# Eight-core fused block: first transfers split into pieces, separate PSUM banks for the feed-forward's second pair, new instruction orders

## The chip, the cores and the metric

The kernel runs as one program on all 8 cores of a Trainium2 chip. The cores share nothing; each has four of the 32 sequences. The time is device microseconds from launch to the end of the slowest core, so the slowest core alone decides. Engines: PE (matmul; PEld is its weight load), DVE (vector), ACT (scalar, activations), POOL (GpSimd), SP (here only the queue that issues DMAs). Each engine runs its own list of instructions strictly in the written order and waits at semaphores.

## The reference, cut to what matters

Per sequence: 128 tokens x 256 features `x`, and a context of the same shape.

```
x = x + tanh(g_xattn[0]) * A0(layernorm(x), ctx, ctx)   # 8 heads of 32, no projections, softmax
x = x + tanh(g_ffn[0])   * F0(layernorm(x))             # Win 256->64, per channel 16 relu units, Wout 64->256
x = x + tanh(g_xattn[1]) * A1(layernorm(x), ctx)        # 16 heads of 64: w_q, w_kv, w_out, gamma, beta, gate
x = x + tanh(g_ffn[1])   * F1(layernorm(x))             # 32 experts of 128, top 8 of 4 groups, 2 shared experts
```

In F0 `s = xn @ Win + bin`, `h = relu(s[..., None] * W1 + b1)`, `g = sum(h * W2) + b2`, `out = g @ Wout + bout`.

## The kernel before, in words

A core handles NB = 4 blocks b of 128 tokens (its four sequences), in two pairs p. Products that need full precision are done in three passes (`three_passes`, L63): both operands are split into a high part (written by ACT, rounded to fp32r) and a low part (POOL or DVE: value minus high), and high*high, low*high, high*low are added in PSUM. The order of the work on each engine is written out by hand at the end of `build` (SP from L1262, POOL from L1284, DVE from L1353, ACT from L1516, PE from L1648). There is no planner; an instruction whose semaphore isn't there yet holds everything behind it on its engine.

Stages, as PE passes through them:

- **A0**, blocks 0 to 3. DVE computes mean and variance of a block (`moments`, L164 to L166), POOL the inverse deviation (`inverse_deviation`, L175, L178), DVE the normalised block (`apply`, L184). PE turns it (`transposed`, L420, needs the identity matrix `ident`), DVE copies it (`queries`, L478), PE makes the scores (L437) against keys that ACT or POOL has masked from the transposed context (`mask_keys`, L531; `mask_keys_pool`, L554), DVE takes maxima (L483), ACT exponentials (L544), PE turns the probabilities (L453), ACT and DVE copy them (L516), PE multiplies by the context (`values`, L463), turns the result back (L471), DVE scales it and adds it to x (L505, L523).
- **Projections** for A1, 26 units that `fill(pe, i)` makes in PSUM banks 6 and 7 in turn and `copy` carries off (ACT the even, DVE the odd ones): units 0 to 3 and 8 to 11 the keys of pair 0 and 1, 4 to 7, 12, 13, 15, 16 the values, 14 and 21 (kind X) the turned, normalised input of A1 of pair 0 and 1 (L300), 17 to 20 and 22 to 25 the queries. Unit i waits until unit i-2 is copied away. They are spread between the steps of A0 and F0. After X, ACT applies gamma and beta and splits (`copy_input`, L373, L377), DVE makes the low part (`low_input`, L381), and only then can a Q unit start. The weights come in four chunks (key, value, query, out); ACT makes each quarter's high part (`w.high`, L234), POOL the low part (`w.low`, L239). `w.load(3)` (out) waits for the value chunk's low parts, `w.load(2)` (query) for the key chunk's, as they reuse the raw buffers.
- **F0**, per pair: PE `transposed` (L599), ACT `copy_input` (L625), PE `first_product` (L609), then eight pairs of ACT `hidden` (L638, writes relu to one of two banks) and DVE `second_sums` (L649, L652, adds it to g, one after the other), PE `last_product` (L617), DVE `residual` (L659). Then come `norm2` (moments, POOL, apply) and unit X.
- **A1**, eight steps of 8 heads: scores (L712), maxima (L772), exponentials (L810), division (L780), transposes (L724), values (L743), output projection. Then the router and **34 experts**, three passes each; from about 113 us to 253 us of the trace PE does nothing else.

Input transfers are all issued by SP, one queue: `block0` (identity, mask rows, gates, x of pair 0, transposed context of pair 0: 580 KB), `block1` (the same for pair 1, 512 KB), then halves of 512 KB of the value and key weights in turn, the constants `pack_b` (607 KB) after the first two halves, and `ctx` (512 KB) last.

PSUM banks of F0: input turned in 3 and 3, first product in 2 and 3, last product in 2 and 3 (pair 0, pair 1), relu results of both pairs in banks 0 and 1.

## Time and profile before

| | us |
|---|---|
| median of 3 runs | 262.03 (261.91 to 262.22) |
| the profiled execution | 262.59 |
| span of its slowest core (core 2) | 260.7 |
| spans of all cores | 257.2 to 260.7 |
| PE busy, core 2 | 240.9 (92%) |
| DVE, ACT, POOL busy | 181.3, 147.0, 122.3 |

The span runs from a core's first instruction to its last; the profiled execution has 1.9 us outside it. In the rows, times count from the span's start. A row of the timeline merges neighbouring instructions of one line; its bracket is the idle time before it and what ended that.

### The profile page before, as it was taken

How to read it: one execution, taken by the hardware profiler on the slowest of the kernel's cores; microseconds unless marked ns; L12 is line 12 of the kernel's file. 1: busy time of each engine (PE TensorE's matmuls, PEld its weight loads, DVE VectorE, ACT ScalarE, POOL GpSimd, SP SyncE). 2: the span in 40 equal slices, each digit the busy share in tenths (PEclk: the TensorE clock that was granted, in tenths of full speed). 3: DMA queues.
4: the chain of work that ended last, by engine and by line, in shares of the span. 5: the costliest groups of instructions: out<-in, count | busy, mean ns of one | idle time of the engine just before them, and what ended most of it. 6: DMA issues, size and time to landing. Idle time of an engine off the chain costs nothing.

```text
span 260.7 us, 4792 instructions; the slowest of 8 cores (257.2 to 260.7 us)
## 1 busy us (share of the span) xinstructions
PE 240.9 (92%) x1680; PEld 208.5 (80%) x1680; DVE 181.3 (70%) x384; ACT 147.0 (56%) x389; POOL 122.3 (47%) x114
## 2 busy tenths in 40 slices
PE   0499999959699999999999999999999999999994
PEld 0277778849698988899888888888888888888893
DVE  0665669776678999737958486776867667686765
ACT  1588878754499989536327453535445353443422
POOL 0596765935100029544868935444353544535202
PEclk9999999989999999999999999999999999999999
DMA  6961340000040002301123331323324132330002
GB/s 148 308 213 25 140 162 4 0 0 3 18 167 0 3 0 64 122 3 60 60 63 120 124 116 66 121 73 112 93 91 119 62 121 77 107 106 17 0 0 80
DMA packets 6934, 20.64 MB, mean 79 GB/s; under 512 B 768, under 2 KB 1280, under 8 KB 6656
## 3 DMA queue, kind: packets, MB, share of 16 engines
q1 hardware_dynamic: 6624, 20.09, 24.2%
q8 instruction: 13, 0.21, 0.4%
q10 hardware_dynamic: 288, 0.26, 0.3%
q14 instruction: 9, 0.07, 0.1%
HBM read 19.83 MB, written 0.52 MB: 78 GB/s over the span
## 4 chain that ended last, share of the span: by engine, by line
PE 84%; DVE 6%; DMA 3%; POOL 2%; issue 2%; ACT 1%; DVEq 1%; POOLq 0%
PE banks L65 22%; PE banks L67 21%; PE banks L66 21%; PE banks L743 3%; PE banks L310 3%; PE banks L712 3%; PE banks L724 3%; DMA block<-in_block 3%; PE banks L437 2%; DVE x_normed L184 1%; POOL attn_w_low L239 1%; POOL n_rstd L178 1%; DVE block L1158 1%; PE banks L453 1%; PE banks L420 1%
## 5 line engine op out<-in xcount | busy, mean ns | idle before, releaser
L1117 POOL TENSOR_TENSOR w_low<-w_raw,w_high 128x768 fp32r<-128x768 f32 x34 | 64.6, 1900 | 52.7 <-ACT w_high L1091 52.7
L1106 ACT ACTIVATE gu_high<-gu 128x512 fp32r<-128x512 f32 (+1 forms) x35 | 21.6, 619 | 71.1 <-PE banks L67 63.4
L1158 DVE SCALAR_TENSOR_TENSOR block<-banks,combine,block 128x256 f32<-128x256 f32 x130 | 54.0, 477 | 1.5 <-PE banks L67 1.5
L67 PE MATMUL banks<-hT_low,w_high 128*128 128x512 f32 (+1 forms) x144 | 54.9, 381 | 0.0
L66 PE MATMUL banks<-hT_high,w_low 128*128 128x512 f32 (+1 forms) x144 | 54.6, 379 | 0.0
L65 PE MATMUL banks<-hT_high,w_high 128*128 128x512 f32 (+1 forms) x144 | 54.4, 378 | 0.0
L1127 DVE TENSOR_TENSOR gu<-silu,banks 128x512 f32<-128x512 f32 x34 | 23.4, 689 | 37.0 <-ACT silu L1098 36.9
L65 PE MATMUL banks<-w_high,gu_high 128*128 128x256 f32 x136 | 38.1, 280 | 0.5 <-DVE block L1158 0.5
L66 PE MATMUL banks<-w_high,gu_low 128*128 128x256 f32 x136 | 37.8, 278 | 0.0
L67 PE MATMUL banks<-w_low,gu_high 128*128 128x256 f32 x136 | 37.7, 278 | 0.0
L67 PEld LDWEIGHTS banks<-hT_low,w_high 128*128 128x128 f32 x144 | 27.1, 188 | 4.8
L66 PEld LDWEIGHTS banks<-hT_high,w_low 128*128 128x128 f32 x144 | 27.0, 188 | 4.3
L65 PEld LDWEIGHTS banks<-hT_high,w_high 128*128 128x128 f32 x144 | 27.0, 188 | 4.1
L1091 ACT ACTIVATE w_high<-w_raw 128x768 fp32r<-128x768 f32 x34 | 28.6, 840 | 0.0
L65 PEld LDWEIGHTS banks<-w_high,gu_high 128*128 128x128 f32 x136 | 25.5, 188 | 2.0 <-DVE gu_low L1137 0.7
L66 PEld LDWEIGHTS banks<-w_high,gu_low 128*128 128x128 f32 x136 | 25.7, 189 | 1.3
L239 POOL TENSOR_TENSOR attn_w_low<-attn_w_raw,attn_w_high 128x512 fp32r<-128x512 f32 x16 | 20.6, 1299 | 11.3 <-ACT attn_w_high L234 11.2
L67 PEld LDWEIGHTS banks<-w_low,gu_high 128*128 128x128 f32 x136 | 25.6, 188 | 0.0
L810 ACT ACTIVATE probs<-banks,a_minus_max 128x128 f32<-128x128 f32 x64 | 23.1, 428 | 0.6 <-DVE a_minus_max L772 0.6
L175 POOL TENSOR_TENSOR n_veps<-n_mv,eps 128x1 f32<-128x1 f32 x12 | 2.4, 196 | 43.0 <-DVE n_mv L166 42.9
L1098 ACT ACTIVATE silu<-banks 128x512 f32<-128x512 f32 x34 | 20.3, 597 | 1.8 <-PE banks L67 1.8
L1137 DVE TENSOR_TENSOR gu_low<-gu,gu_high 128x512 fp32r<-128x512 f32 (+1 forms) x27 | 17.8, 663 | 0.0
(150 smaller groups left out, 474.1 us busy)
## 6 DMA issues: line engine op xcount, KB each, us to landing
w_raw<-in_experts SPq DMA_DIRECT2D x34, 384.0 KB, 3.0
attn_w_raw<-in_attn_kv SPq DMA_DIRECT2D x4, 512.0 KB, 11.2
attn_w_raw<-in_attn_w SPq DMA_DIRECT2D x2, 1024.0 KB, 5.5
constants_b<-in_pack_b SPq DMA_DIRECT2D x1, 607.0 KB, 11.2
block<-in_block SPq DMA_DIRECT2D x1, 580.0 KB, 6.8
block<-in_block SPq DMA_DIRECT2D x1, 512.0 KB, 8.0
ctx<-in_ctx SPq DMA_DIRECT2D x1, 512.0 KB, 13.5
out_x<-block SPq DMA_DIRECT2D x2, 128.0 KB, 1.8
```

Of the source, the lines that this page charges most:

```text
L65: pe.matmul(out, ah, bh, start=first, stop=False)
L66: pe.matmul(out, al, bh, start=False, stop=False)
L67: return pe.matmul(out, ah, bl, start=False, stop=last)
L239: pool.tensor_tensor(self.l[c][:, at], self.raw[:, c % 2, at], self.h[c][:, at].bitcast(F32), ALU.subtract)\
L810: ins = act.activation(self.pr[:, par, hh, :], self.k.bank[2 * par + e][:, m * P:m * P + P], ACT.Exp, bias=self.nmax[:, par, e * 4 + m:e * ...
L1091: act.activation(self.wh[:, r, :], self.raw[:, e % RAW, :], ACT.Copy).then_inc(self.high_done, 1)
L1098: act.activation(self.silu[:, e % 2], self.BG[e % 2][:], ACT.Silu).then_inc(s["silu_done"], 1)
L1106: act.activation(self.gh[:, e % 2, t], self.gu[:, e % 2, t], ACT.Copy).then_inc(s["hi_done"], 1)
L1117: pool.tensor_tensor(self.wl[:, r, :], self.raw[:, e % RAW, :], self.wh[:, r, :].bitcast(F32), ALU.subtract)\
L1127: dve.tensor_tensor(self.gu[:, e % 2], self.silu[:, e % 2], self.BU[e % 2][:], ALU.mult)\
L1137: eng.tensor_tensor(self.gl[:, e % 2, t], self.gu[:, e % 2, t], self.gh[:, e % 2, t].bitcast(F32), ALU.subtract).then_inc(s["lo_done"], 1)
L1158: dve.scalar_tensor_tensor(xb, self.outputs(e, b), self.router.comb[:, b, e:e + 1], xb, ALU.mult, ALU.add)\
```

## The change

**Transfers.** `block0` and `block1` have a new column order and are loaded in five pieces. The projection's key weights come in quarters of 256 KB instead of halves, the context `ctx` in two halves, and `pack_b` last of the early loads. Each piece has a semaphore of its own, and each reader waits for its piece. Before, a reader of pair 0's x, of the identity or of the masks waited for all of `block0`.

**Masks.** ACT's `mask_keys` works block by block (two activations of 128x256 per block instead of two of 128x512 for the pair); the keys in `ctxT` lie by block.

**F0's banks.** Pair 1 gets turned input in bank 4, first product in bank 4, last product in bank 4, relu results in banks 5 and 3. Its waits on pair 0's steps go, its `transposed` waits for A0's last residual instead; A1's first two scores wait for steps of F0 that free banks 0 to 3, and A1's first transposes (banks 4, 5) for F0's last residual.

**Orders.** All five lists are permuted, no instruction is added or dropped in them apart from those named.

```diff
-PACK_A = {"ident": P, "head_rows": 2, "gates": 5, "unused": 1}
+BLOCK0 = {"head_rows": 2, "gates": 5, "unused": 1, "x0": D, "ident": P, "ctxT0": D, "ctxT1": D, "x1": D}
+BLOCK1 = {"x2": D, "x3": D, "ctxT2": D, "ctxT3": D}
+PIECES = {"x0": (0, "head_rows", "x0"), "ctxT0": (0, "ident", "ctxT0"), "b1": (0, "ctxT1", "x1"),
+          "x23": (1, "x2", "x3"), "ctxT23": (1, "ctxT2", "ctxT3")}
...
     def moments(self, dve, b):
         if self.source is None:
-            dve.wait_ge(self.k.block_loaded[b // 2], 16)
+            dve.wait_ge(self.k.x_loaded[b], 16)
...
     def context_high(self, act, p):
-        act.wait_ge(self.k.block_loaded[p], 16)
+        for b in (2 * p, 2 * p + 1):
+            act.wait_ge(self.k.ctxT_loaded[b], 16)
...
-        self.BX, self.BS, self.BOUT = (k.bank[3], k.bank[3]), (k.bank[2], k.bank[3]), (k.bank[2], k.bank[3])
-        self.h = [k.bank[i][:, 0:2 * P] for i in range(2)]
+        self.BX, self.BS, self.BOUT = (k.bank[3], k.bank[4]), (k.bank[2], k.bank[4]), (k.bank[2], k.bank[4])
+        self.h = [[k.bank[i][:, 0:2 * P] for i in pair] for pair in ((0, 1), (5, 3))]
...
         if p == 1:
-            pe.wait_ge(s["xt_copied"], 1)
+            pe.wait_ge(self.a0.sem["added"], NB)
...
         if j >= 2:
             act.wait_ge(s["g_step"][p], j - 1)
-        elif p == 1:
-            act.wait_ge(s["g_step"][0], self.HALF - 1 + j)
...
         elif u == 0:
-            pe.wait_ge(self.ffn.sem["o_added"], NB)
+            pe.wait_ge(self.ffn.sem["g_step"][0], self.ffn.HALF)
+        else:
+            pe.wait_ge(self.ffn.sem["o_added"], NB // 2)
+            pe.wait_ge(self.ffn.sem["g_step"][1], self.ffn.HALF)
...
         def _(sp):
-            k.load_block(sp, 0)
-            k.load_block(sp, 1)
+            k.load_piece(sp, 'b1')
+            k.load_piece(sp, 'x0')
+            k.load_piece(sp, 'ctxT0')
+            k.load_piece(sp, 'x23')
+            w.load_keys(sp, 0)
+            w.load_keys(sp, 1)
+            w.load_keys(sp, 2)
+            k.load_piece(sp, 'ctxT23')
             w.load_half(sp, 1, 0)
-            w.load_half(sp, 0, 0)
+            w.load_keys(sp, 3)
+            w.load_half(sp, 1, 1)
+            k.load_context(sp, 1)
+            k.load_context(sp, 0)
             k.load_more_constants(sp)
-            w.load_half(sp, 1, 1)
-            w.load_half(sp, 0, 1)
-            k.load_context(sp)
...
             w.low(pool, 0, 1)
+            k.gate_biases(pool)
+            w.low(pool, 0, 2)
+            w.low(pool, 0, 3)
+            norm1.inverse_deviation(pool, 0)
+            norm1.inverse_deviation(pool, 1)
+            ffn.add_bias(pool, 0)
             ffn.hidden_biases(pool)
...
             norm2.moments(dve, 0)
             norm2.moments(dve, 1)
-            proj.copy(dve, False, 11)
+            ffn.second_sums(dve, 1, 0)
+            ffn.second_sums(dve, 1, 1)
+            ffn.second_sums(dve, 1, 2)
             norm2.apply(dve, 0)
             norm2.apply(dve, 1)
-            ffn.second_sums(dve, 1, 0)
-            ffn.second_sums(dve, 1, 1)
             proj.copy(dve, False, 13)
-            ffn.second_sums(dve, 1, 2)
-            proj.low_input(dve, 0)
-            proj.copy(dve, False, 15)
             ffn.second_sums(dve, 1, 3)
             ffn.second_sums(dve, 1, 4)
+            proj.copy(dve, False, 15)
+            proj.low_input(dve, 0)
             ffn.second_sums(dve, 1, 5)
...
             a0.transposed(pe, 0)
+            a0.transposed(pe, 1)
             a0.scores(pe, 0, 0)
-            a0.transposed(pe, 1)
             a0.scores(pe, 0, 1)
...
             proj.fill(pe, 11)
+            ffn.transposed(pe, 1)
             ffn.last_product(pe, 0)
-            ffn.transposed(pe, 1)
+            ffn.first_product(pe, 1)
             proj.fill(pe, 12)
-            ffn.first_product(pe, 1)
             proj.fill(pe, 13)
             proj.fill(pe, 14)
             proj.fill(pe, 15)
             proj.fill(pe, 16)
             proj.fill(pe, 17)
+            ffn.last_product(pe, 1)
             proj.fill(pe, 18)
-            ffn.last_product(pe, 1)
             proj.fill(pe, 19)
...
             a1.scores(pe, 2)
+            proj.fill(pe, 24)
             a1.transposed_probs(pe, 0)
-            proj.fill(pe, 24)
...
             ex.gate_and_up(pe, 2)
             ex.down(pe, 0)
             ex.gate_and_up(pe, 3)
+            ex.gate_and_up(pe, 4)
             ex.down(pe, 1)
-            ex.gate_and_up(pe, 4)
+            ex.down(pe, 2)
             ex.gate_and_up(pe, 5)
-            ex.down(pe, 2)
             ex.down(pe, 3)
```

On ACT, F0's hidden steps of pair 1 follow `copy_input(1)` directly, with the weight splits that stood ahead of them moved between and behind them; the expert splits `weights_high` 0 and 1 move later into A1.

## Rows read from the trace of the kernel before

**Rows 1.** Page, first part: busy us, share of the span, instructions.
```profile
PE 240.9 (92%) x1680; PEld 208.5 (80%) x1680; DVE 181.3 (70%) x384; ACT 147.0 (56%) x389; POOL 122.3 (47%) x114
```

**Rows 2.** Table of the cores: span and mean granted PE clock.
```profile
core 0: 259.6 us, clock 0.999
core 1: 257.2 us, clock 1.000
core 2: 260.7 us, clock 0.993
```

**Rows 3.** Timeline, first moments on DVE, cores 0, 1 and 2 (start, us, ...).
```profile
6.01 0.43 DVE L164 BATCH_NORM_STATS2 n_stats<-block 128x6 f32<-128x256 f32 x1 [6.01 <-DMA block<-in_block]
...
4.40 0.43 DVE L164 BATCH_NORM_STATS2 n_stats<-block 128x6 f32<-128x256 f32 x1 [4.40 <-DMA block<-in_block]
...
7.51 0.43 DVE L164 BATCH_NORM_STATS2 n_stats<-block 128x6 f32<-128x256 f32 x1 [7.51 <-DMA block<-in_block]
```

**Rows 4.** Windows, core 2: stretch, length, busy us by engine, granted clock, DMA.
```profile
16.60:51.50 34.90, 34.18 (x258) 26.89 (x258) 23.66 (x57) 27.84 (x88) 24.99 (x33) 1.00 0.19 70
...
55.80:60.20 4.40, 4.38 (x12) 3.46 (x13) 2.74 (x6) 2.94 (x6) 1.89 (x2) 0.61 0.00 0
60.20:66.90 6.70, 6.70 (x54) 6.49 (x52) 4.39 (x11) 2.08 (x4) 2.70 (x6) 1.00 0.01 2
...
72.00:253.30 181.30, 181.30 (x1268) 161.49 (x1269) 132.21 (x276) 99.81 (x254) 81.05 (x54) 1.00 0.23 74
```

**Rows 5.** Windows, core 2: from before the first byte to the landing of `block0`.
```profile
2.00:7.50 5.50, 0.00 (x0) 0.00 (x0) 0.00 (x0) 0.00 (x1) 0.00 (x0) 1.00 0.94 228
```

**Rows 6.** Timeline, start of the work, core 2: PE, DVE.
```profile
9.78 0.66 PE L420 MATMUL banks<-block,x_normed 128*128 128x128 f32 x2 [9.78 <-DVE x_normed L184]
...
11.04 1.23 PE L437 MATMUL banks<-qT,a_qT 64*128 64x256 f32 x4 [0.61 <-DVE a_qT L478]
...
10.81 0.40 DVE L184 TENSOR_SCALAR x_normed<-block,n_mv,n_rstd 128x256 f32<-128x256 f32 x1
```

**Rows 7.** Timeline, around the first unit X, core 2: PE, DVE, ACT.
```profile
54.24 0.63 PE L300 MATMUL banks<-block,x_normed 128*128 128x128 f32 x4 [1.67 <-DVE x_normed L184]
...
55.82 0.51 PE L65 MATMUL banks<-attn_w_high,ctxT_high 128*128 128x512 f32 x1 [0.95 <-DVE v L358]
...
51.45 2.65 DVE L184 TENSOR_SCALAR x_normed<-block,n_mv,n_rstd 128x256 f32<-128x256 f32 x2 [0.59 <-POOL n_rstd L178]
...
54.02 0.53 DVE L649 TENSOR_SCALAR f_g<-banks,constants_b 128x256 f32<-128x256 f32 x1
...
51.09 0.99 ACT L638 ACTIVATE banks<-banks,f_b,constants_b 128x256 f32<-128x256 f32 x2
...
51.38 2.57 POOL L239 TENSOR_TENSOR attn_w_low<-attn_w_raw,attn_w_high 128x512 fp32r<-128x512 f32 x2
```

**Rows 8.** Timeline, around the second unit X, core 2.
```profile
63.15 1.03 PE L617 MATMUL banks<-constants_b,f_g 128*128 128x256 f32 x4
...
68.23 0.63 PE L300 MATMUL banks<-block,x_normed 128*128 128x128 f32 x4 [1.19 <-DVE x_normed L184]
...
71.97 0.36 PE L65 MATMUL banks<-xT_high,attn_w_high 128*128 128x256 f32 x1 [1.12 <-DVE xT_low L381]
```

**Rows 9.** Timeline, core 1: the first projection unit and both units X.
```profile
10.91 3.78 PE L310 MATMUL banks<-block,attn_w_raw 128*128 128x256 f32 x8
...
52.27 0.63 PE L300 MATMUL banks<-block,x_normed 128*128 128x128 f32 x4 [1.63 <-DVE x_normed L184]
...
64.67 0.63 PE L300 MATMUL banks<-block,x_normed 128*128 128x128 f32 x4 [1.19 <-DVE x_normed L184]
```

**Rows 10.** Timeline, core 2: the first projection unit.
```profile
13.97 2.76 PE L310 MATMUL banks<-block,attn_w_raw 128*128 128x256 f32 x8
```

**Rows 11.** Page, last part: DMA issues, KB each, median us to landing.
```profile
attn_w_raw<-in_attn_w SPq DMA_DIRECT2D x2, 1024.0 KB, 5.5
...
ctx<-in_ctx SPq DMA_DIRECT2D x1, 512.0 KB, 13.5
```

More of the change, by code:

```diff
@@ L76, in __init__ @@
         self.bank = [self.two_banks[i // 2][:, i % 2 * BANK:i % 2 * BANK + BANK] for i in range(8)]
-        self.blocks = [sb("block0", [P, PACK_A_WIDTH + 4 * D]), sb("block1", [P, 4 * D])]
-        self.pack_a = self.blocks[0][:, 0:PACK_A_WIDTH]
+        self.blocks = [sb("block0", [P, sum(BLOCK0.values())]), sb("block1", [P, sum(BLOCK1.values())])]
         self.pack_b = sb("constants_b", [P, sum(PACK_B.values())])
@@ L199, in __init__ @@
         self.loaded = [sem(f"attn_w_loaded{i}") for i in range(2)]
-        self.half_loaded = [[sem(f"attn_{n}_loaded{i}") for i in range(2)] for n in ("key", "value")]
+        self.key_loaded = [sem(f"attn_key_quarter_loaded{q}") for q in range(QUARTERS)]
+        self.half_loaded = [None, [sem(f"attn_value_loaded{i}") for i in range(2)]]
         self.high_done, self.low_done = ([sem(f"attn_w_{n}_done{c}") for c in range(4)] for n in ("high", "low"))
@@ L304, in fill @@
         if kind == "K" and p == 0:
-            pe.wait_ge(k.block_loaded[0], 16)
-            pe.wait_ge(w.half_loaded[w.KEY][n // 2], 16)
+            for b in range(2):
+                pe.wait_ge(k.ctxT_loaded[b], 16)
+            pe.wait_ge(w.key_loaded[n], 16)
             raw = w.raw[:, 0, w.quarter(n)].rearrange("p (k n) -> p k n", k=K2)
@@ L1438, in _ @@
             a1.maxima(dve, 1)
+            proj.copy(dve, False, 23)
             a1.normalised(dve, 0)
-            proj.copy(dve, False, 23)
             a1.maxima(dve, 2)
+            a1.normalised(dve, 1)
             a1.copy_probs0(dve, 0)
-            a1.normalised(dve, 1)
             a1.maxima(dve, 3)
@@ L1467, in _ @@
             a1.normalised(dve, 6)
+            router.shared_weights(dve)
             a1.low_output(dve, 4)
-            a1.residual(dve, 1)
             a1.copy_probs0(dve, 6)
@@ L1659, in _ @@
             a0.scores(pe, 1, 1)
+            proj.fill(pe, 2)
+            a0.values(pe, 0)
             a0.scores(pe, 2, 0)
-            a0.values(pe, 0)
-            proj.fill(pe, 2)
+            a0.scores(pe, 2, 1)
             a0.turned_back(pe, 0)
             proj.fill(pe, 3)
-            a0.scores(pe, 2, 1)
             a0.transposed_probs(pe, 1, 0)
@@ L1804, in layouts @@
         "x": f["x"],
-        "block0": np.concatenate([constants, x[:, 0], ctxT[:, 0]], axis=2),
-        "block1": np.concatenate([x[:, 1], ctxT[:, 1]], axis=2),
+        "block0": np.concatenate([block0[n] for n in BLOCK0], axis=2),
+        "block1": np.concatenate([block1[n] for n in BLOCK1], axis=2),
         "ctx": f["ctx_1024"].reshape(CORES, NB, P, D).transpose(0, 2, 1, 3).reshape(CORES, P, NB * D),
```

273 lines of the change are left out of this document (140 added, 133 removed).

## The prediction

> **What bounds the kernel now.** I read the page's engine shares first, then the cores, then windows by stage, then the idle rows of PE. PE is busy for 240.9 us of 260.7 [rows 1], so a gain has to come out of the 20 us in which it isn't, or from its slow clock. The windows [rows 4] say where these are. From 72.0 to 253.3 us PE is busy throughout (181.30 of 181.30): there is nothing to win there, and what is won earlier arrives at the end whole. From 16.6 to 51.5 it lacks 0.7 us. What is left is three places:
>
> - the start: PE's first matmul is at 9.78 [rows 6], released by the first normalised block, and that by the landing of `block0` at 7.51 [rows 3];
> - 51.5 to 60.2 around the first unit X: PE idles 1.67 and 0.95 us [rows 7], and then works at a granted clock of 0.61 on average, partly at the lower of its two levels;
> - 66.9 to 72.0 around the second X: 1.19 and 1.12 us idle [rows 8].
>
> The cores show that the start counts fully. Span minus first moments is 253.6, 252.8 and 253.2 us on cores 0, 1, 2 [rows 2, 3], while the landing varies from 4.4 to 7.5. The slowest core is the one whose `block0` lands last.
>
> The price of the slow clock comes from two cores. From unit X to unit X it is 68.23 - 54.24 = 13.99 us on core 2 [rows 7, 8] and 64.67 - 52.27 = 12.40 on core 1 [rows 9]: 1.59 us. But core 1 spends 3.78 us in its first projection unit against 2.76 on core 2 [rows 9, 10], slow clock too. So a core without the late drop isn't the whole 1.59 us ahead.
>
> **Start, transfers.** Before, everything waits for the 580 KB of `block0`. Now `b1` (256 KB), `x0` (132 KB) and `ctxT0` (192 KB) come in this order, the same bytes. Moments of block 0 need the first 388 KB, two thirds. Data flows from about 2.3 us; in 5.5 us the queue moved 228 GB/s, 1.25 MB [rows 5], twice `block0`. So `block0` waited for its slowest engine, not for the total. If that engine works in order, x0 lands at 2.3 + 0.67 x 5.2 = 5.8 instead of 7.5, and `ctxT0` with the identity at about 7.6, plus a few tenths for two more issues and shorter rows: 7.9. From first moments to the first matmul is 9.78 - 7.51 = 2.27, so PE could start at 8.1, just after the identity. That is 1.7 us. Now both blocks are turned before the first scores, and the second block is normalised only after `queries(0)` (before, at 10.81 [rows 6]): the scores wait about 0.4 us more than the 0.61 of before, and maxima come after. I take 1.2 us. Bounds: 0 if `ctxT0` is late by as much as x0 is early, or slightly below zero (0.3 us) if small rows slow the queue; 1.7 above.
>
> Behind the start, ACT is no later: masks need `ctxT0` (two activations per block, half as long each), key quarters lie ahead of the values in the queue. The value weights land later, by 768 KB of the queue or some 3 us, and the low part of value quarter 3 is made behind six other POOL jobs; I place it 0.7 us ahead of unit 4. Also tight is the query weight load: it waits for the last key low part and takes 5.5 us [rows 11], and now ACT wants it ahead of `hidden(0,1)`. I find 0.3 us of room. I charge 0.3 us for such small waits of PE in 16 to 48 us, between 0 and 1.5.
>
> **Middle, first X.** Why does PE wait 1.67 us there? `norm2.apply` of two blocks takes 2.65 us, from 51.45 [rows 7], though one takes 0.4 alone [rows 6]; POOL's two low parts run in exactly that time (51.38, 2.57 us). Behind it DVE does F0's sum at 54.02, while its hidden step began at 51.09: nearly 3 us in which pair 1 stands still for DVE's order. Then `copy(13)` is late too, hence 0.95 us. The new bank assignment as such gives nothing: `hidden(1,0)` at 51.09 came long after pair 0's last sum. The order does. PE makes `first_product(1)` one unit (1.4 us) earlier and before unit 12, ACT goes straight to `hidden(1,0..2)`, DVE does three sums, then the applies. By my working with the row durations, moments of norm2 end about 2 us after `last_product(0)` as before, the sums (0.5 us each) fill POOL's 0.9 us, the applies end at 52.4 on the old clock less 1.0, and PE comes to X about 0.9 us before that. Copy 13 stands directly behind the applies, so the second gap of 0.95 goes. Gain 1.67 + 0.95 - 0.9 = 1.7. Bounds: 0 (both gaps come back, in other places) and 2.6.
>
> **Clock.** With PE idle for 0.9 instead of 2.6 us there, I expect it to stay at full clock. On core 2 that is worth 1.59, but the slowest core will then be one like core 0, whose start was slow: 259.6 against 260.7 [rows 2]. So 1.1 us. Bounds 0 and 1.6.
>
> **Middle, second X.** Now PE reaches it earlier by the above, and PE alone doesn't decide: the chain hidden, sums, last product, residual, norm2, X must be earlier as well. Its eight sums begin nearly 3 us earlier, and `last_product(1)` stands one unit ahead. On DVE copy 17 now stands behind the last sums. I find last product at about 57.5 (before 63.15 [rows 8], 1.1 to 1.6 of that clock), residuals 0.9, two moments 1.2, POOL 0.9, applies 0.7: x ready at 62.5, just when PE has done units 18 to 20 (four units and a last product take the 6.7 us of rows 4). So the 1.19 us go. The 1.12 us behind the first two scores stay at about 1.0, since `maxima(0)` (1.2 us) still stands ahead of `low_input(1)` on DVE. Gain 1.3. Bounds 0 and 2.3.
>
> **A1, router, experts: 0.** PE is full [rows 4]; a permutation can only add waits. The two expert splits of 0.8 us that move out of its densest part leave it more room, and unit 24 ahead of the first transposes covers a division. In the experts' start `down(2)` comes 2.8 us earlier in PE's list and needs the routing, which DVE now finishes ahead of `add(1)` (1.7 us); I find it ready 2 us ahead. Bounds: -0.5 to +1.5 (slower).
>
> **Sum**, against the profiled execution: 262.6 - 1.2 + 0.3 - 1.7 - 1.1 - 1.3 = 257.6. It stands 0.56 above the median of 262.03, so the forecast is **257.0 us**.
>
> **A rule weighed.** The Trainium skill (SBUF — State Buffer, Who interferes with whom) says that a vector `tensor_scalar` in its two-port mode and a GpSimd operation shut each other out for a whole instruction, whichever starts first. The 2.65 us beside POOL's 2.57 us [rows 7] agree; the first rival below works out what it would do here.
>
> **Rivals.**
>
> *The applies still collide with POOL.* Place: `norm2.apply(0..1)`, and the applies of norm0 for blocks 2 and 3, beside which POOL now does both masks. Two applies took 2.65 instead of 0.75 us. For: the new POOL list has its low part for query quarter 3 right behind norm2's inverse deviation. Against: ACT's high part for it comes only after three hidden steps; I place the low part 0.1 us behind the start of the second apply, and the sum takes no collision. One collision costs 1.0 us at X, and the longer idle time brings the slow clock back (1.1 of the sum): 257.0 + 2.1 = 259.1.
>
> *The start gains nothing.* The identity is in the third piece, and if the slowest engine isn't in order, or the other core of the pair gets its data first, PE starts at 9.8 as before: 258.2 us, inside the range.
>
> *Slower: the constants.* `pack_b` is now the last of 4.3 MB. On POOL `gate_biases` waits for it, behind which stand the key low parts of quarters 2 and 3; behind these the query weight load (5.5 us), ACT's high part of it, and all of `hidden(0,1)` onward. POOL gets there at 27.4 us by my working, and the last early transfer of before landed at 5.1 + 13.5 = 18.6 [rows 11]. From 27.7 on each microsecond of lateness costs one; to eat up the 5.0 us gained it has to land after 32.7. With 14 us of delay needed and the same bytes, this is unlikely; it ends at 262.6 or more.
>
> *The change doesn't do what it says*: the order moves the waits elsewhere. PE stays idle in the middle as before, in smaller pieces and at full clock. Start and clock alone: 262.0 - 1.2 - 1.1 + 0.3 = 260.0.
>
> **Numbers.** The forecast with its own spread (255.5 to 258.6, the unpaid start included) 0.62; applies collide 0.14; waits moved 0.12; constants or another wait of that size 0.08; the rest 0.04 is a gain beyond 7 us, where more of the idle time closes. All bounds at their best give 262.0 - 1.7 - 2.6 - 1.6 - 2.3 = 253.8. The range 254.8 to 260.4 leaves out both tails. This kernel's measurement can tell about 0.2% (0.5 us) from no change. Faster 0.88, within 0.2% 0.04, slower 0.08.
>
> **What would show it.** Right: first moments on the slowest core near 5.8 and first matmul near 8.1; one gap ahead of L300 of at most 1 us at the first X and none at the second; no window under full clock between 50 and 60 us; `norm2.apply` pairs at 0.75 us; last product of pair 1 five microseconds earlier; about 181 us from the first A1 query unit behind the second X to the end, as now (253.3 - 72.0). Wrong: `x0` landing at 7 us or later; a POOL wait for `pack_b`; ACT waiting for the query weights; new idle rows of PE behind 72 us, above all at A1's transposes and values or at `down(1)` and `down(2)`.

## The result, and the profile after

The changed kernel takes **258.96 us** (median of 4, 257.76 to 260.93) against 262.12 for the kernel before, timed beside it (261.91 to 262.57): ratio 0.988, interval 0.9849 to 0.9911. A second timing of it gave 258.85 (258.23 to 259.29) against 262.28: 0.9875, interval 0.9857 to 0.9892. The forecast was 257.0, range 254.8 to 260.4. The time is in the range, 2.0 us above the forecast, and above the band of 255.5 to 258.6 to which the prediction gave 0.62. The profiled execution (257.76) is the quickest of its four, and the others lie up to 3.2 us above it. The ratios and intervals leave out the few executions, of the kernel before too, in which cores ran at a granted clock of 0.8 to 0.9 and which took 270 to 294 us.

The table of the cores of the changed kernel: span and mean granted clock.

```profile
core 2: 255.1 us, clock 1.000
...
core 5: 255.2 us, clock 1.000
...
core 7: 255.6 us, clock 1.000
```

All eight end within 1.7 us in this execution, where they lay 3.5 apart before; in the slowest of the four they lie 4.5 apart (254.6 to 259.1). No core shows the 0.993 of [rows 2] any more. Page, first part (busy us, share of the span, instructions), slowest core, now core 7:

```profile
PE 240.7 (94%) x1680; PEld 208.3 (81%) x1680; DVE 179.3 (70%) x384; ACT 147.5 (58%) x391; POOL 120.7 (47%) x114
```

Against [rows 1] PE's 240.9 us are the same work. The span lost idle time only. Timeline of core 7, the start of DVE and the rows of PE with idle time in front of them up to 66.61, and a few beside them (line numbers have moved: L171 is the moments, L436 A0's transposes, L614 F0's input turned, L315 a unit X, L191 `apply`):

```profile
4.27 0.43 DVE L171 BATCH_NORM_STATS2 n_stats<-block 128x6 f32<-128x256 f32 x1 [4.27 <-DMA block<-in_block]
...
6.53 0.67 PE L436 MATMUL banks<-block,x_normed 128*128 128x128 f32 x2 [6.53 <-DMA block<-in_block]
8.04 0.69 PE L436 MATMUL banks<-block,x_normed 128*128 128x128 f32 x2 [0.84 <-DVE x_normed L191]
...
10.67 3.78 PE L326 MATMUL banks<-block,attn_w_raw 128*128 128x256 f32 x8
...
33.22 0.66 PE L614 MATMUL banks<-block,x_normed 128*128 128x128 f32 x4 [0.39 <-DVE x_normed L191]
34.66 1.10 PE L624 MATMUL banks<-a_qT,constants_b 128*128 128x256 f32 x4 [0.20 <-ACT a_qT L640]
40.02 0.64 PE L479 MATMUL banks<-probsT,ctx 128*32 128x128 f32 x16 [0.36 <-ACT probsT L532]
46.01 0.66 PE L614 MATMUL banks<-block,x_normed 128*128 128x128 f32 x4 [0.77 <-DVE x_normed L191]
52.10 0.63 PE L315 MATMUL banks<-block,x_normed 128*128 128x128 f32 x4 [0.80 <-DVE x_normed L191]
...
57.27 1.13 PE L632 MATMUL banks<-constants_b,f_g 128*128 128x256 f32 x4
...
62.79 0.63 PE L315 MATMUL banks<-block,x_normed 128*128 128x128 f32 x4
...
66.61 0.35 PE L67 MATMUL banks<-xT_high,attn_w_high 128*128 128x256 f32 x1 [1.11 <-DVE xT_low L397]
```

Read from the top: the first block's data is there at 4.27 where [rows 3] had 7.51, PE starts at 6.53 instead of 9.78 [rows 6], the 1.67 us in front of the first X [rows 7] are 0.80, the 1.19 in front of the second [rows 8] are gone, and the 1.12 behind the scores are still 1.11. New are the small waits at 33.22, 34.66 and 46.01; the 0.36 at 40.02 was 0.20 before (at 41.52), and the 0.84 at 8.04 stands in the place of the 0.61 in front of the first scores [rows 6]. The two applies of core 7, in its timeline:

```profile
51.23 0.73 DVE L191 TENSOR_SCALAR x_normed<-block,n_mv,n_rstd 128x256 f32<-128x256 f32 x2
...
51.84 1.29 POOL L253 TENSOR_TENSOR attn_w_low<-attn_w_raw,attn_w_high 128x512 fp32r<-128x512 f32 x1 [1.16 <-ACT attn_w_high L248]
```

POOL's next low part begins at 51.84, when the pair of applies, which ends at 51.96, is all but done. Three windows of core 7 (stretch, length, busy us of PE, PEld, DVE, ACT, POOL, granted clock, DMA):

```profile
49.00:52.90 3.90, 3.10 (x16) 2.25 (x15) 3.56 (x10) 3.19 (x8) 2.49 (x4) 1.00 0.00 0
52.90:54.40 1.50, 1.50 (x8) 1.20 (x8) 0.63 (x3) 1.47 (x3) 1.50 (x3) 1.00 0.00 0
...
66.70:248.00 181.30, 181.30 (x1266) 161.10 (x1267) 132.14 (x275) 99.81 (x254) 79.72 (x54) 1.00 0.24 75
```

The pair of applies takes 0.73 us instead of 2.65, the clock around the first X is 1.00 instead of 0.61 [rows 4, 7], and PE is again full for 181.30 us behind the second X.

Where the gain stands at each place, by the starts of PE's rows on the slowest cores (core 2 before: [rows 6 to 8]; F0's first turned input of before is the row below):

```profile
34.88 0.66 PE L599 MATMUL banks<-block,x_normed 128*128 128x128 f32 x4
```

| PE reaches | before, core 2 | after, core 7 | gain so far |
|---|---|---|---|
| first matmul | 9.78 | 6.53 | 3.25 |
| F0's first input | 34.88 | 33.22 | 1.66 |
| first X | 54.24 | 52.10 | 2.14 |
| second X | 68.23 | 62.79 | 5.44 |
| first query unit behind it | 71.97 | 66.61 | 5.36 |
| end of the span | 260.7 | 255.6 | 5.1 |

Half of the start's gain, 1.59 us, is gone at the second row. 1.02 us of that is the pace of the first projection unit: 3.78 us on core 7, 2.76 on core 2 [rows 10]. The rest is waits: 0.84 and 0.39 us, where before had the 0.61.

### The profile page after: what moved, and what is told of

It is laid out like the page before. It is cut to its first block, busy times and chain, and to the rows that moved or that the text cites. A ratio compares the mean times of both kernels' runs of the same rounds, so it can differ in the third digit from the quotient of the medians.

```text
span 255.6 us, 4804 instructions; the slowest of 8 cores (253.9 to 255.6 us)
## 1 busy us (share of the span) xinstructions
PE 240.7 (94%) x1680; PEld 208.3 (81%) x1680; DVE 179.3 (70%) x384; ACT 147.5 (58%) x391; POOL 120.7 (47%) x114
## 4 chain that ended last, share of the span: by engine, by line
PE 87%; DVE 5%; issue 2%; DMA 2%; ACT 1%; DVEq 1%; POOL 0%; SPq 0%; ACTq 0%
PE banks L67 23%; PE banks L69 22%; PE banks L68 22%; PE banks L326 4%; PE banks L763 3%; PE banks L729 3%; PE banks L744 3%; PE banks L453 2%; DMA block<-in_block 2%; DVE block L1178 1%; PE banks L469 1%; PE banks L436 1%; PE banks L632 1%; PE banks L479 1%; PE banks L886 1%
## 5 line engine op out<-in xcount | busy, mean ns | idle before, releaser
L1137 POOL TENSOR_TENSOR w_low<-w_raw,w_high 128x768 fp32r<-128x768 f32 x34 | 63.1, 1858 | 51.8 <-ACT w_high L1111 51.8
## 6 DMA issues: line engine op xcount, KB each, us to landing
attn_w_raw<-in_attn_kv SPq DMA_DIRECT2D x4, 256.0 KB, 7.8
block<-in_block SPq DMA_DIRECT2D x3, 256.0 KB, 6.4
ctx<-in_ctx SPq DMA_DIRECT2D x2, 256.0 KB, 9.8
```

Source lines behind the costliest of these rows:

```text
L1137: pool.tensor_tensor(self.wl[:, r, :], self.raw[:, e % RAW, :], self.wh[:, r, :].bitcast(F32), ALU.subtract)\
```

## The experiments

Each ratio is against the kernel before, timed beside it on the same chip. The runs are spread over three chips, so kernels timed on different ones are best compared by their ratios.

**1. The parts.** Two kernels, each with half of the change.

*Transfers only*: pieces, loads, block-wise masks as after; banks and all lists (but SP's) as before.

The edit against the changed kernel, on ACT; the other engines in the same way:

```diff
             w.context_high(act, 0)
             a0.mask_keys(act, 0)
             a0.mask_keys(act, 1)
-            w.high(act, 0, 0)
-            w.high(act, 0, 1)
+            w.context_high(act, 1)
+            w.high(act, 1, 0)
+            w.high(act, 1, 1)
...
-        self.BX, self.BS, self.BOUT = (k.bank[3], k.bank[4]), (k.bank[2], k.bank[4]), (k.bank[2], k.bank[4])
+        self.BX, self.BS, self.BOUT = (k.bank[3], k.bank[3]), (k.bank[2], k.bank[3]), (k.bank[2], k.bank[3])
```

> New pieces, new load order, masks block by block; all instruction lists and banks as before. Theory: PE starts by the first landings, some 2 us earlier on the slowest core, and everything behind keeps its gaps: both gaps at the first unit X (1.67 and 0.95 us), 1.19 and 1.12 at the second. Expected 260.3 us (-1.8), between 259.5 and 261.2. Rival (the lists need the old arrival order): the value weights arrive about 3 us later and ACT, which wants them before the first exponentials, waits; then no gain or slower, 262 or more.

264.33 us (262.88 to 266.05), ratio 1.0078 [1.0053, 1.0103]: **slower than before**. Timeline of core 6, its slowest, ACT and PE:

```profile
13.36 0.63 ACT L263 ACTIVATE ctxT_high<-block 128x512 fp32r<-128x512 f32 x1 [5.86 <-DMA block<-in_block]
...
15.53 1.15 ACT L248 ACTIVATE attn_w_high<-attn_w_raw 128x512 fp32r<-128x512 f32 x2 [1.54 <-DMA attn_w_raw<-in_attn_kv]
...
18.21 1.06 PE L453 MATMUL banks<-qT,a_qT 64*128 64x256 f32 x4 [3.43 <-ACT probs L559]
```

The old ACT list has `context_high(1)` in third place, behind pair 0's masks. Its data is now the eighth transfer and lands at 13.4 us; A0's exponentials stand behind it, and PE pays 3.43 us. The granted clock of this core is 0.50 from 18.5 to 21.5 us, just behind that wait. The outcome is the rival's, but its wait, the one for the value weights, is only 1.54 us of it.

*Transfers only, `context_high(1)` moved away*:

```diff
             a0.mask_keys(act, 1)
-            w.context_high(act, 1)
...
             ffn.copy_input(act, 0)
+            w.context_high(act, 1)
```

> The kernel with only the new transfers (264.3 us), and one instruction of ACT moved: the high part of pair 1's transposed context from third place to behind F0's input copy. In the trace ACT waits up to 5.9 us there for the eighth transfer. Theory: that wait was the whole loss; 260.3, between 259.7 and 261.2. Rival (also the value weights, which ACT splits ahead of the first exponentials and which now land 3 us later, hold it): ACT then waits for them instead, and it is 261.5 to 263.5.

265.74 us (264.62 to 266.33), ratio 1.0109 [1.0072, 1.0145]. The rival's wait is there: on core 0 ACT now waits 4.93 us for the value weights instead. The time is above the rival's 261.5 to 263.5 too; core 0, the slowest of the profile, also runs the experts at a slower pace (experiment 5, about 2 us), so not all of it is this wait.

```profile
13.29 1.15 ACT L248 ACTIVATE attn_w_high<-attn_w_raw 128x512 fp32r<-128x512 f32 x2 [4.93 <-DMA attn_w_raw<-in_attn_kv]
```

So the new order of transfers doesn't pay with the old lists, and taking one obstacle out of such a list uncovered the next.

*Orders only*: new lists and banks; transfers, SP's list and the readers' waits on whole blocks and halves as before.

```diff
-            k.load_piece(sp, 'b1')
-            k.load_piece(sp, 'x0')
-            k.load_piece(sp, 'ctxT0')
...
+            k.load_block(sp, 0)
+            k.load_block(sp, 1)
```

> The changed kernel with the transfers of before (two blocks, halves, constants in the middle), new lists and banks. Theory: gains of the middle only, 2.6 to 3.5 us, less than the slow clock where it returns: 259.5 us, between 258.8 and 260.5, landing of block0 6 to 7.5 us on the slowest core. Rival (the gain of the lists hangs on early keys): ACT waits for the key weights ahead of the first exponentials, and it is 261 or more.

260.51 us (259.29 to 260.75), ratio 0.993 [0.991, 0.995]. On that chip the change as a whole gave 258.85 (the second timing), so of its 3.4 us the orders alone bring 1.8 and the transfers, on top of the orders, 1.7 (1.4 by the ratios). That is 1 us less than expected of the orders. Idle rows of PE, core 5 (same kind of row, lines shifted by two):

```profile
10.33 0.69 PE L438 MATMUL banks<-block,x_normed 128*128 128x128 f32 x2 [0.84 <-DVE x_normed L193]
35.00 0.66 PE L616 MATMUL banks<-block,x_normed 128*128 128x128 f32 x4 [0.39 <-DVE x_normed L193]
...
41.79 0.64 PE L481 MATMUL banks<-probsT,ctx 128*32 128x128 f32 x16 [0.35 <-ACT probsT L534]
47.74 0.66 PE L616 MATMUL banks<-block,x_normed 128*128 128x128 f32 x4 [0.73 <-DVE x_normed L193]
```

The new small waits are here too, in the same places and sizes: they come with the orders, not with the transfers. ACT waits 2.11 us on this core for the key weights, the sign of the rival, but then another 0.58 for DVE in front of the first exponential, so this wait costs PE nothing. Cores 2, 3, 5 and 6, the slowest two of the profile among them, run the experts at the slower pace of experiment 5.

*The changed kernel itself, timed again* beside these, with no edit:

> The changed kernel once more, for its spread. Its four executions lay between 257.8 and 260.9 us, those of before between 261.9 and 262.6. My reading: from the first A1 query unit to the end nothing varies (181.3 us on every core), so the spread comes from the landing of the first pieces, 3.9 to 4.3 us in the one profile. Expected: median 258.5 to 259.5, executions up to 3 us apart, and a core that is late in the profile is late by its first landings. Rival: the spread sits in the middle (slow clock at one of the new waits); then spans differ at equal landings.

258.85 us, as told above. The 257.0 of the forecast doesn't come out here either. The reading that nothing varies behind the query unit fell: core 4, the slowest of this profile, takes 1.4 us longer there than the others (experiment 5). Core 0, whose third piece came last (first matmul at 7.84), is the second slowest.

**2. The banks.** The changed kernel with F0's second pair in the banks, and with the waits, of before.

```diff
-        self.h = [[k.bank[i][:, 0:2 * P] for i in pair] for pair in ((0, 1), (5, 3))]
+        self.h = [[k.bank[i][:, 0:2 * P] for i in pair] for pair in ((0, 1), (0, 1))]
...
         if p == 1:
-            pe.wait_ge(self.a0.sem["added"], NB)
+            pe.wait_ge(s["xt_copied"], 1)
...
         if j >= 2:
             act.wait_ge(s["g_step"][p], j - 1)
+        elif p == 1:
+            act.wait_ge(s["g_step"][0], self.HALF - 1 + j)
```

> The changed kernel with the feed-forward's second pair back in the banks of before and all waits that go with them. Theory: the first hidden step of pair 1 comes after pair 0's last sum anyway, so the time stays within 0.3 us of the changed kernel. Rival: in the new order pair 1's first product and hidden steps come so close to pair 0's last product that the shared banks bind: 0.5 to 1.5 us slower than the changed kernel, a new wait of ACT in hidden or of PE at A1's first scores.

258.42 us (257.84 to 259.0), ratio 0.9863 [0.9845, 0.988], against 0.9875 with the new banks. The intervals overlap: the new banks bring nothing that can be measured, as the prediction had it.

**3. The collision at the first X**, in the kernel before. One wait is added on POOL, so that its two low parts run behind the applies instead of beside them:

```diff
             norm2.inverse_deviation(pool, 0)
+            pool.wait_ge(norm2.xn_ready, 2)
             w.low(pool, 2, 3)
             w.low(pool, 3, 2)
```

> The kernel before with one wait added: POOL makes the low parts of query quarter 3 and out quarter 2 only after norm2 has been applied to pair 0. Theory (collision): the two applies take 0.75 us together instead of 2.65, the first unit X comes 1.7 us earlier, its idle time of 1.67 us goes, and with it the slow clock in half of the cores: 262.3 - 1.7 to 262.3 - 3.3, so 259.0 to 260.6. Rival (list order): the applies are late for DVE's order, not for POOL; then the second low part is late instead and the time stays at 262 or above.

259.78 us (259.42 to 261.11) against 262.71, ratio 0.9896 [0.9861, 0.9932]: the theory held, not the rival. Core 2, DVE, POOL and PE:

```profile
48.93 0.73 DVE L184 TENSOR_SCALAR x_normed<-block,n_mv,n_rstd 128x256 f32<-128x256 f32 x2 [0.60 <-POOL n_rstd L178]
...
49.75 2.53 POOL L239 TENSOR_TENSOR attn_w_low<-attn_w_raw,attn_w_high 128x512 fp32r<-128x512 f32 x2 [0.85 <-DVE x_normed L184]
...
51.39 0.51 PE L65 MATMUL banks<-attn_w_high,ctxT_high 128*128 128x512 f32 x1 [0.89 <-DVE v L358]
```

The applies take 0.73 instead of 2.65 us, PE's gap in front of the first X is gone, and from X to X it is 12.30 to 12.34 us on every core, so no core loses the 1.59 us of slow clock; before, cores 2, 4, 5 and 6 took 13.96 to 13.99. What the collision cost is shown: 2.7 us by the ratio, 2.9 by the times, with all that followed. One added wait is worth nearly as much as the whole change; beside all its orders without the transfers (0.993 [0.991, 0.995]) it looks better, but the intervals overlap.

**4. The start.** Two more orders of the first three transfers.

```diff
             k.load_piece(sp, 'b1')
-            k.load_piece(sp, 'x0')
             k.load_piece(sp, 'ctxT0')
+            k.load_piece(sp, 'x0')
```

> The changed kernel with the first three transfers in the order b1, ctxT0, x0: x of block 0 has all 580 KB ahead of or with it instead of 388. Theory (transfers of the queue come in order and the bytes ahead count, at the 200 GB/s or so at which 388 KB arrived 1.9 us after 2.3): x0 lands at 5.2 instead of 4.2 us, the first matmul at 7.4 instead of 6.5, and the time is 0.9 us above the changed kernel, 259.7. Rival A (an engine of the queue is late by itself, as the 4.4 to 7.5 us of the cores of before suggest, and the last piece meets it): x0 lands between 4.8 and 7.5 by the core, the slowest core loses 2 to 3 us, 261. Rival B (the start isn't on the path to the end, since other waits take it up before 33 us): first matmul later, F0's first input at the same time, 258.9.

260.97 us (260.56 to 261.17), ratio 0.9911 [0.9877, 0.9945], against 0.9875 to 0.988 for the changed kernel. First moments, cores 3 and 7:

```profile
7.50 0.43 DVE L171 BATCH_NORM_STATS2 n_stats<-block 128x6 f32<-128x256 f32 x1 [7.50 <-DMA block<-in_block]
...
4.63 0.43 DVE L171 BATCH_NORM_STATS2 n_stats<-block 128x6 f32<-128x256 f32 x1 [4.63 <-DMA block<-in_block]
```

The same bytes ahead, and 4.63 to 7.50 us by the core, the spread of `block0` in [rows 3] (4.40 to 7.51). As second transfer the same piece lands between 3.77 and 4.30 on all eight cores of the changed kernel, and between 3.7 and 5.0 in every profile of a kernel that has it there. So it isn't the bytes ahead at one rate: the first 388 KB come at a steadier time, the last of the first 580 up to 3 us later on one core than on another. That was rival A. PE's first matmul is 2.1 us later on the mean of the cores (8.55 against 6.41), F0's first input 2.2 us (34.51 against 32.30), so the start is on the path to there. Against the changed kernel's second timing (means of 6.95 and 32.99) it is 1.6 and 1.5 us. The ratio shows 0.3 to 0.4%, or 0.9 us, with intervals that overlap; how much of it reaches the end of the slowest core isn't settled by that.

In the changed kernel it is `ctxT0` with the identity that comes third. PE, core 0 of the second timing:

```profile
7.84 0.69 PE L436 MATMUL banks<-block,x_normed 128*128 128x128 f32 x2 [7.84 <-DMA block<-in_block]
```

Its normalised block had been ready since 6.3; it waited for the identity. The lateness has moved to a piece whose reader has 2 us of slack, and a part of it comes through on some cores in some executions.

*x0 first of all*, `b1` third:

```diff
-            k.load_piece(sp, 'b1')
             k.load_piece(sp, 'x0')
             k.load_piece(sp, 'ctxT0')
+            k.load_piece(sp, 'b1')
```

> The changed kernel with the first three transfers in the order x0, ctxT0, b1: only 132 KB ahead of the first moments and 324 KB ahead of the identity. Theory (bytes ahead count): x0 lands at about 3.0, the identity at 3.9, the first matmul is at 5.3 (2.27 us behind the moments), 1.2 us earlier; block 1 comes with 580 KB at 5.2, a microsecond later than now, so its input is turned at about 7.5 and the wait in front of it grows from 0.84 to about 1.5; the scores, which need both in PE's list, come about 0.4 us earlier: 258.5. Rival (the second block sets the scores): PE's first matmul is earlier and nothing else, the second input is turned 1 us later than now, and the time is 0.5 to 1 us above the changed kernel, 259.6.

260.11 us (259.74 to 260.95), ratio 0.9885 [0.9854, 0.9916]. Core 1:

```profile
3.66 0.43 DVE L171 BATCH_NORM_STATS2 n_stats<-block 128x6 f32<-128x256 f32 x1 [3.66 <-DMA block<-in_block]
...
7.55 0.43 DVE L171 BATCH_NORM_STATS2 n_stats<-block 128x6 f32<-128x256 f32 x1 [3.20 <-DMA block<-in_block]
...
8.15 0.38 DVE L191 TENSOR_SCALAR x_normed<-block,n_mv,n_rstd 128x256 f32<-128x256 f32 x1
```

Both expectations missed: x0 does land at 2.9 to 3.7 us, but the first matmul comes later than in the changed kernel, 7.46 to 8.68, since DVE's list has the moments of block 1 ahead of the first apply. DVE stands 3.20 us in front of `b1`. The time is the changed kernel's within the interval, though F0's first input is turned at 33.94 on the mean of the cores, 1.6 us later than in the first timing of the changed kernel and 1.0 later than in the second.

**5. The experts' start.** The changed kernel, from the experts' first products on with all four lists of before.

```diff
             ex.gate_and_up(pe, 3)
-            ex.gate_and_up(pe, 4)
             ex.down(pe, 1)
-            ex.down(pe, 2)
+            ex.gate_and_up(pe, 4)
             ex.gate_and_up(pe, 5)
+            ex.down(pe, 2)
```

> The changed kernel with the lists of before from the first expert products on (PE from gate_and_up(2), DVE from the first routing part, ACT from silus(0), POOL's order of low parts). In 7 of 32 cores of four kernels with the new lists an expert takes 4.17 us instead of 4.13 from about 131 us to the end, 1.4 us in all; in none of 16 cores with the old lists. Theory (the new expert start brings it): no such core, executions within 0.6 us of each other, median 258.2. Rival (chance, or the start of the span decides): one or two such cores again, spread and median as the changed kernel, 258.9.

**257.76 us** (257.0 to 258.07), ratio 0.9804 [0.9768, 0.9839]: 1.1 us under the changed kernel by the times, 1.9 by the ratios. Its executions spread over 1.1 us; the changed kernel's did over 3.2 in one timing and over 1.1 in the other, so the spread alone says little. From the first query unit behind the second X to the last matmul it takes 185.13 to 185.27 us on all cores; the changed kernel takes 185.5, or, on some cores, 186.9 (none in the profile of the result, core 4 in the second timing, cores 3 and 7 with the banks undone, cores 2, 3, 5 and 6 with the orders alone, three and four cores in the two runs of experiment 4). What differs on such a core is the pace of PE. Windows of the second timing, core 4 and then core 5:

```profile
131.50:249.00 117.50, 117.50 (x677) 103.06 (x676) 80.09 (x167) 53.53 (x84) 55.37 (x32) 1.00 0.28 85
...
131.50:249.00 117.50, 117.50 (x689) 103.74 (x689) 81.30 (x170) 52.94 (x84) 54.95 (x31) 1.00 0.28 85
```

PE has no idle time and a granted clock of 1.00 on both. ACT makes one `silu` for each expert; two of its rows that lie 25 experts apart, on core 4 and then on core 5:

```profile
139.01 0.60 ACT L1118 ACTIVATE silu<-banks 128x512 f32<-128x512 f32 x1
...
243.51 0.60 ACT L1118 ACTIVATE silu<-banks 128x512 f32<-128x512 f32 x1 [0.70 <-PE banks L69]
```

```profile
138.43 0.60 ACT L1118 ACTIVATE silu<-banks 128x512 f32<-128x512 f32 x1
...
241.76 0.60 ACT L1118 ACTIVATE silu<-banks 128x512 f32<-128x512 f32 x1 [0.68 <-PE banks L69]
```

104.50 us against 103.33: an expert takes 4.18 us on core 4 and 4.13 on core 5, the same from one expert to the next, which makes 1.4 us by the end.

It is not the experts' order alone that does it. With one wait more in the kernel before (experiment 3) cores 0, 2 and 4 took 186.7 to 187.3 us; so did cores 0, 2, 4 and 6 of the transfers with `context_high` late, which have the old lists. In all eight cores of the kernel before it was 185.2 to 185.8. So that no core of this run has the slower pace may be chance, and what selects the pace stays open. Shown is only the 0.3 us that every core gains.

*The same, with DVE's low part of A1's second input first:*

```diff
-            a1.maxima(dve, 0)
             proj.low_input(dve, 1)
+            a1.maxima(dve, 0)
```

> The changed kernel with two parts of its lists as before or turned: from the experts' first products on, all four lists as before the change, and on DVE the low part of A1's second input ahead of the first maxima of A1. Theory (the old experts' start lets every core take 185.2 us from the first query unit behind the second X to the last product, as in the run with the old experts' start alone, and the 1.11 us of PE in front of that query unit are DVE's order): the query unit comes 0.7 to 0.9 us earlier against the second X, 256.9 to 257.3 us in all, and no core at 186.7 us or more. Rival A (maxima pushed back make A1's exponentials and transposes late, the gap only moves): the unit comes earlier, but new idle time of PE behind it, and the time stays at 257.8. Rival B (the old experts' start had no part in the slower pace of some cores, it was chance that none showed it): one to four cores again need 186.7 to 187.3 us from that unit on, and the time is 258.5 to 259.

259.25 us against 263.0, ratio 0.9843 [0.9816, 0.9871]: 0.4% above the 0.9804 with the experts' start alone, with intervals that overlap. The traces are plainer: from the query unit to the last matmul every core takes 186.1 to 186.2 us, 0.9 more than there. Core 0, PE and DVE, and POOL beside it; then the same DVE row of the changed kernel, core 0:

```profile
65.65 0.36 PE L67 MATMUL banks<-xT_high,attn_w_high 128*128 128x256 f32 x1 [1.11 <-DVE xT_low L397]
69.64 1.16 PE L729 MATMUL banks<-kT,qT 64*128 64x128 f32 x16 [0.88 <-ACT probs L830]
...
64.52 0.99 DVE L397 TENSOR_TENSOR xT_low<-xT,xT_high 128x512 fp32r<-128x512 f32 x1 [2.82 <-ACT xT_high L393]
...
64.21 0.75 POOL L851 TENSOR_TENSOR x_plus_bias<-block,gated_bias 128x256 f32<-128x256 f32 x1
```

```profile
64.20 0.68 DVE L397 TENSOR_TENSOR xT_low<-xT,xT_high 128x512 fp32r<-128x512 f32 x1
```

Theory and rival A both expected the query unit earlier. It isn't: it starts 3.81 us behind X on core 0, against 3.82 in the changed kernel. The low part begins 0.3 us earlier against X, right behind ACT's high part, but now meets POOL's x_plus_bias and takes 0.99 instead of 0.68 us. And the maxima, 1 us later, open 0.88 us in front of A1's next scores, which is what every core lost. No core has the slower pace, against rival B. The Trainium skill (SBUF — State Buffer, Who interferes with whom) says that a vector instruction with both inputs in SBUF contends with a GpSimd instruction that reads SBUF; the 0.99 beside POOL against 0.68 agree.

**6. A warm start.** The changed kernel with 12 products of zeros on PE before its first real one.

```diff
+            dve.memset(k.pr[:, 0, 0, :], 0.0).then_inc(warm_set, 1)
...
+            pe.wait_ge(warm_set, 1)
+            for _ in range(12):
+                pe.matmul(k.bank[7][:, 0:P], k.pr[:, 0, 0, :], k.pr[:, 0, 0, :], start=True, stop=True)
```

> The changed kernel with 12 extra matmuls of 128x128 on zeros on PE before its first real one, while it waits for the first piece; their result isn't read. From first matmul to F0's first transposes cores take 25.2 to 26.7 us, and the first projection unit 2.3 to 3.8 us instead of 1.9, as long as the slow clock lasts. Theory: PE reaches full clock before the real work, all cores take 24 us or less for this stretch and the spread of 1.5 us between cores goes: 257.0, between 256.2 and 257.8. Rival (ACT's exponentials and the landings set the pace there, not PE): gain under 0.5 us, or a loss if the extra matmuls end after the identity has landed.

258.15 us against 262.71, ratio 0.9812 [0.9774, 0.985], against 0.9875 to 0.988 for the changed kernel. The first projection unit takes 1.97 to 1.99 us on six cores, and F0's first input is turned at 29.9 to 31.0 there instead of 31.5 to 33.2. PE of core 2, then of core 0, then a window of core 0:

```profile
1.04 5.49 PE L1679 MATMUL banks<-probs 128*128 128x128 f32 x24 [1.04 <-DVE probs L1380]
...
9.29 1.99 PE L326 MATMUL banks<-block,attn_w_raw 128*128 128x256 f32 x8
```

```profile
6.78 0.44 PE L436 MATMUL banks<-block,x_normed 128*128 128x128 f32 x2 [1.19 <-DMA block<-in_block]
...
10.68 3.78 PE L326 MATMUL banks<-block,attn_w_raw 128*128 128x256 f32 x8
```

```profile
9.00:11.00 2.00, 2.00 (x9) 1.18 (x8) 1.78 (x6) 1.01 (x2) 1.45 (x4) 0.50 1.03 393
```

On core 0 the products of zeros ended at 5.59, earlier than on core 2, and the identity came at 6.78, no later than on some of the warm cores; PE stood for 1.19 us, then 0.84, the granted clock fell to 0.50, and the unit took 3.78 us again. The idle time alone doesn't decide it: core 5 stood for 1.82 us, then 0.84, and its unit took 1.99. Of the 2 us which the warm cores win, a part goes again: from the query unit on, the cores take 185.7 to 187.7 us instead of 185.5. Cores 3 and 6 run the experts at the slower pace. Apart from that, all cores lose 0.2 to 0.8 us ahead of the experts, for the most part in waits of 0.16 to 0.37 us in front of L877, the turned input of the router, which the changed kernel doesn't have.

*Warm start and the experts' start of before:*

> The changed kernel with the experts' start of before, and with 12 products of zeros (128x128) on PE before its first real one. Theory (the two gains are independent: 1.1 us from the experts' start, 1.5 to 2.5 us of slow clock at the start): all cores take about 185.2 us from the first query unit behind the second X to the end, the first projection unit takes 2.0 us instead of 2.4 to 3.8, and the time is 256.0 to 256.8 us, below every kernel so far. Rival (a core that has had full clock from the start pays it back in the experts, as the run with the warm start showed 185.7 to 187.7 us there): those 0.5 to 2 us come back with the old experts' start too, and the time is 257.5 to 258.3.

258.15 us (256.0 to 258.45), ratio 0.9793 [0.976, 0.9827]: 256.0 is the lowest time of any run, but the ratio is not to be told from the 0.9804 without the warm start. The rival's number came, by another way in part: five cores started warm, but on three the clock fell again after PE had stood for 0.8 to 1.7 us in front of its first real product (first unit 2.5 to 3.8 us), and core 1 of these sets the span of 256.5. Core 0 took 187.4 us from the query unit on, with the old experts' lists, so they don't exclude the slower pace either.

## Why the prediction came out as it did

**Start, −1.2 forecast.** The step that failed is the landing of x0, and its bound. x0 landed at 4.27, not 5.8: "if that engine works in order" put the lateness of `block0` evenly on its bytes, two thirds of the way for two thirds of them. Experiment 4 shows that the lateness sits in the last third. PE's start gained 3.25 us on the slowest cores, beyond the stated bound of 1.7. The second block's wait, for which I charged 0.4, cost 0.23 (0.84 where 0.61 stood), so the start as I had defined it gave 3.0. But the first unit took 3.78 us on core 7 instead of the 2.76 on core 2. I had noted that core 1's took 3.78, and took 0.5 us off the clock term for it; it cost 1.0. Measured on top of the orders, the transfers brought 1.4 to 1.7 us.

**Small waits, +0.3.** Mis-sized: 0.39 + 0.20 + 0.36 + 0.77 = 1.72 us of idle time between 16 and 48 us on core 7, where before PE lacked 0.7 from 16.6 to 51.5 [rows 4]. That is +1.0, 0.7 more than charged, inside the bound of 1.5. They come with the orders; DVE's apply releases two of them, ACT's copies two. None is the wait that I feared, at the value weights, the query weights or `pack_b`.

**First X, −1.7, clock −1.1, second X −1.3.** The mechanism held in each: gap of 0.80 (forecast 0.9), 0.95 gone, clock 1.00, second X without a gap, 1.11 left (forecast 1.0), last product of pair 1 at 57.27 (forecast 57.5). By the gaps they gave more than the forecast 4.1 us: 1.82, 1.59 and 1.20, as core 2 had the late drop of the clock and core 7 none. Yet from the first matmul to the query unit PE takes 60.08 us for 62.19, which is 2.1: 1.0 went to the slow first unit, 1.0 to the small waits, 0.2 to the second block's wait, and for 0.3 I have no place. The orders alone gave 1.8 us. Experiment 3 shows the cause of the 2.65 us apart from all else. The changed kernel misses the collision by little: I had placed POOL's low part 0.1 us behind the start of the second apply, and it starts about 0.3 us behind it. One reason fell: the last 1.1 us were put down to `maxima(0)` ahead of `low_input(1)`. With that order turned the gap stays 1.11 (experiment 5); ACT's high part and POOL hold it as well.

**Banks, 0.** Right (experiment 2).

**A1, router, experts, 0 (−0.5 to +1.5).** A miss too, inside its bound. The new experts' start costs 0.3 us on every core (185.5 against 185.2), and the old lists in its place gave 1.1 us or more. What lies beyond the 0.3 goes with the cores that run the experts at the slower pace, +1.4 us each; that the old lists keep them out is not shown.

**The sum** gave 257.6 for the profiled execution and that one took 257.76. That agreement is luck and proves no single term: a start larger by 1.8 us (3.0 for 1.2) stands against small waits larger by 0.7, a slow first unit that cost 1.0 where the clock gave only 0.5 more than its term (1.59 for 1.1), the experts' start (0.3) and 0.3 more outside the span (2.2 for 1.9). And the step from there to the median was wrong. I subtracted 0.56, as before's profiled execution stood above its median; here it stood 1.2 below. In the other timing's profile, 259.29, it stood 0.4 above. With eight cores, each with some chance of a late third piece (first matmul at 7.8 instead of 6.5), a slow first unit (3.8 instead of 2.4) or the slow pace (+1.4), the slowest of an execution mostly has one of them. In the second timing it was core 4, with the last two:

```profile
core 3: 255.2 us, clock 1.000
core 4: 257.1 us, clock 1.000
core 5: 255.3 us, clock 1.000
```

Of the rivals, the collision did not come back at the first X (0.73 us), though the measured 258.96 lies beside that rival's 259.1 and not beside my 257.0: the number alone would have pointed at the wrong mechanism. "The start gains nothing" and the constants didn't occur. "Waits moved elsewhere" is true in part, 1.0 us of it.

## What to carry to other kernels

When a vector instruction takes 1.3 us that takes 0.4 elsewhere, look at what POOL does in that very stretch before reordering anything: here one wait on POOL was worth 2.7 to 2.9 us. Treat the order of the transfers and the lists that consume them as one edit, and keep the most urgent bytes out of the piece that lands late on some cores. With eight cores and the slowest deciding, forecast the median from the chance of a bad core, not from the one execution whose profile you read.

## What the runs showed of the hardware beyond that

- The clock column doesn't show a low level that holds from launch. In the changed kernel the first projection unit takes 3.78 us on core 7 with a granted clock of 1.00 in the window (the row below); with the products of zeros ahead, the same 3.78 us stand in a window of 0.50, and 1.99 us where the clock didn't fall. By their duration, the start of every kernel here without those products runs at the lower level, and the cores leave it at different times (first unit between 2.3 and 3.8 us).

```profile
10.67:14.45 3.78, 3.78 (x11) 2.96 (x10) 1.37 (x4) 3.78 (x19) 2.43 (x3) 1.00 1.08 350
```

- At full clock, PE has two paces in the experts, each steady to the end of a core: 4.13 and 4.18 us an expert, 1.4 us in all. Which one a core takes changes from execution to execution and from kernel to kernel. It stays open; no experiment here sets it.
